# The last batches of a two-layer graph kernel: blocks in an order of their own on each engine

## What was changed

Slots up to 123 stay. In place of slots 124 to 133 each engine gets a function `drain` that lists the same blocks of the same batches in an order of its own. On SP, the loads of `adj` and `x_res` in it get waits for the last reader of the buffer. On DVE, `scores_mask`, which the loop uses too, gets one more wait.

```diff
-    LAST = B + 6
+    DRAIN = B - 4
...
-                for t in range(AFTER, LAST):
+                for t in range(AFTER, DRAIN):
                     slot(t)
+                drain()
...
+            def x_res_used(u):
+                sp.wait_ge(x2_made, u + 1)
+
+            def adj_used(u):
+                sp.wait_ge(scores_masked, u + 1)
+                sp.wait_ge(barred_made, u + 1)
...
 # PE, whole
+            def drain():
+                pair_turned(B - 4)
+                project_qk(B - 4, 2, qk_b_psum, qk_b_made)
+                context(B - 6, h_of=B - 10)
+                scores(B - 4)
+                edges(B - 8, values_of=B - 3)
+                project_qk(B - 4, 0, qk_a_psum, qk_a_made)
+                o_product(B - 6)
+                h_product(B - 9, context_of=B - 6)
+                scores(B - 3)
+                wh_product(B - 7)
+                values(B - 2, edges_of=B - 8)
+                context(B - 5, h_of=B - 9)
+                pair_turned(B - 3)
+                project_qk(B - 3, 0, qk_a_psum, qk_a_made)
+                o_product(B - 5)
+                edges(B - 7, values_of=B - 2)
+                h_product(B - 8, context_of=B - 5)
+                project_qk(B - 3, 2, qk_b_psum, qk_b_made)
+                wh_product(B - 6)
+                context(B - 4, h_of=B - 8)
+                values(B - 1, edges_of=B - 7)
+                scores(B - 2)
+                h_product(B - 7, context_of=B - 4)
+                o_product(B - 4)
+                edges(B - 6, values_of=B - 1)
+                scores(B - 1)
+                context(B - 3, h_of=B - 7)
+                wh_product(B - 5)
+                o_product(B - 3)
+                edges(B - 5, values_of=-1)
+                h_product(B - 6, context_of=B - 3)
+                wh_product(B - 4)
+                context(B - 2, h_of=B - 6)
+                o_product(B - 2)
+                h_product(B - 5, context_of=B - 2)
+                edges(B - 4, values_of=-1)
+                wh_product(B - 3)
+                context(B - 1, h_of=B - 5)
+                edges(B - 3, values_of=-1)
+                o_product(B - 1)
+                h_product(B - 4, context_of=B - 1)
+                wh_product(B - 2)
+                h_product(B - 3, context_of=-1)
+                edges(B - 2, values_of=-1)
+                wh_product(B - 1)
+                edges(B - 1, values_of=-1)
+                h_product(B - 2, context_of=-1)
+                h_product(B - 1, context_of=-1)
...
 # ACT, from its twelfth block on
+                probs_high(B - 4, 0)
+                att_high(B - 8)
+                norm_2_high(B - 6)
+                context_high(B - 5)
+                probs_high(B - 4, 1)
+                values_high(B - 2)
+                scores_exp(B - 3)
+                evacuate_qk(B - 3, 0, qk_a_psum, qk_a_lo_made, qk_a_made)
+                edges_relu(B - 7)
+                h_relu(B - 8)
+                h_exp(B - 8)
+                evacuate_qk(B - 3, 2, qk_b_psum, qk_b_lo_made, qk_b_made)
...
 # DVE, in scores_mask
                     dve.wait_ge(scores_psum, n(u + 1))
+                    if u >= 2:
+                        dve.wait_ge(p_lo_made, n(2 * (u - 1), 2 * TURNS))
...
 # DVE, the end of its drain
+                edges_leaky(B - 2)
+                edges_max(B - 2)
+                att_inverse(B - 2)
+                att_over_sum(B - 2)
+                elu_and_x(B - 3)
+                times_a(B - 1, 0)
+                times_a(B - 1, 1)
+                wh_low(B - 1)
+                edges_leaky(B - 1)
+                edges_max(B - 1)
+                att_inverse(B - 1)
+                att_over_sum(B - 1)
+                elu_and_x(B - 2)
+                elu_and_x(B - 1)
```

More of the change, by code:

```diff
@@ L238, in __call__, with run @@
                 return self.known[n, each]
-            def run(self, slot, before=None):
+            def run(self, slot, drain, before=None):
                 for t in range(FIRST_SLOT, LOOP_SLOT):
@@ L382, in slot @@
                 turn_h2(t - 2)
-            n.run(slot, before)
+            def drain():
+                probs_split(B - 5)
+                turn_probs(B - 5)
+                adj_used(B - 6)
+                load_adj(B - 2)
+                x_res_used(B - 7)
+                load_x_res(B - 3)
+                h2_split(B - 6)
+                turn_h2(B - 6)
+                probs_split(B - 4)
+                turn_probs(B - 4)
+                store_y(B - 10)
+                store_y(B - 9)
+                x_res_used(B - 6)
+                load_x_res(B - 2)
+                h2_split(B - 5)
+                turn_h2(B - 5)
+                adj_used(B - 5)
+                load_adj(B - 1)
+                x_res_used(B - 5)
+                load_x_res(B - 1)
+                store_y(B - 8)
+                probs_split(B - 3)
+                turn_probs(B - 3)
+                h2_split(B - 4)
+                turn_h2(B - 4)
+                probs_split(B - 2)
+                turn_probs(B - 2)
+                h2_split(B - 3)
+                turn_h2(B - 3)
+                store_y(B - 7)
+                probs_split(B - 1)
+                turn_probs(B - 1)
+                store_y(B - 6)
+                store_y(B - 5)
+                h2_split(B - 2)
+                turn_h2(B - 2)
+                h2_split(B - 1)
+                turn_h2(B - 1)
+                store_y(B - 4)
+                store_y(B - 3)
+                store_y(B - 2)
+                store_y(B - 1)
+            n.run(slot, drain, before)
             for j in range(2):
@@ L475, in slot, with drain @@
                 result(t - 5)
-            n.run(slot)
+            def drain():
+                probs_low(B - 5, 0)
+                probs_over_sum(B - 5, 1)
+                att_low(B - 9)
+                x_and_bias(B - 5)
+                probs_low(B - 5, 1)
+                x_and_bias(B - 4)
+                rstd_2(B - 6)
+                qk_low_a(B - 4)
+                probs_over_sum(B - 4, 0)
+                probs_over_sum(B - 4, 1)
+                qk_low_b(B - 4)
+                probs_low(B - 4, 0)
+                probs_low(B - 4, 1)
+                att_low(B - 8)
+                result(B - 9)
+                probs_over_sum(B - 3, 0)
+                rstd_2(B - 5)
+                probs_over_sum(B - 3, 1)
+                qk_low_a(B - 3)
+                result(B - 8)
+                qk_low_b(B - 3)
+                att_low(B - 7)
+                probs_low(B - 3, 0)
+                probs_low(B - 3, 1)
+                x_and_bias(B - 3)
+                rstd_2(B - 4)
+                probs_over_sum(B - 2, 0)
+                probs_over_sum(B - 2, 1)
+                probs_low(B - 2, 0)
+                probs_low(B - 2, 1)
+                att_low(B - 6)
+                result(B - 7)
+                rstd_2(B - 3)
+                probs_over_sum(B - 1, 0)
+                x_and_bias(B - 2)
+                probs_over_sum(B - 1, 1)
+                probs_low(B - 1, 0)
+                probs_low(B - 1, 1)
+                att_low(B - 5)
+                result(B - 6)
+                rstd_2(B - 2)
+                result(B - 5)
+                x_and_bias(B - 1)
+                att_low(B - 4)
+                rstd_2(B - 1)
+                att_low(B - 3)
+                result(B - 4)
+                result(B - 3)
+                att_low(B - 2)
+                att_low(B - 1)
+                result(B - 2)
+                result(B - 1)
+            n.run(slot, drain)
         @block.tensor
@@ L790, in slot, with drain @@
                 probs_high(t, 0)
-            n.run(slot, before)
+            def drain():
+                context_high(B - 6)
+                att_high(B - 9)
+                evacuate_qk(B - 4, 2, qk_b_psum, qk_b_lo_made, qk_b_made)
+                edges_relu(B - 8)
+                probs_high(B - 5, 1)
+                evacuate_qk(B - 4, 0, qk_a_psum, qk_a_lo_made, qk_a_made)
+                edges_exp(B - 8)
+                scores_exp(B - 4)
+                h_relu(B - 9)
+                h_exp(B - 9)
+                norm_2(B - 6)
+                wh_high(B - 7)
+                probs_high(B - 4, 0)
[10 more added lines that the diff above has]
+                evacuate_qk(B - 3, 2, qk_b_psum, qk_b_lo_made, qk_b_made)
+                edges_exp(B - 7)
+                norm_2(B - 5)
+                norm_2_high(B - 5)
+                wh_high(B - 6)
+                att_high(B - 7)
+                probs_high(B - 3, 0)
+                context_high(B - 4)
+                probs_high(B - 3, 1)
+                values_high(B - 1)
+                h_relu(B - 7)
+                h_exp(B - 7)
+                edges_relu(B - 6)
+                scores_exp(B - 2)
+                edges_exp(B - 6)
+                context_high(B - 3)
+                norm_2(B - 4)
+                norm_2_high(B - 4)
+                probs_high(B - 2, 0)
+                wh_high(B - 5)
```

(163 more changed lines are left out.)

## The computation

```python
# layer 0: attention with 8 heads, scores times 2*adj
h = jnp.maximum(_layernorm(x), 0.0)
q, k, v = proj(Wq, bq), proj(Wk, bk), proj(Wv, bv)
scores = jnp.einsum('bhqd,bhkd->bhqk', q, k) * SCALE * (adj + adj)
ctx = jnp.einsum('bhqk,bhkd->bhqd', softmax(scores), v)
x = x + ctx @ Wo.T + bo
# layer 1: graph attention
h = jnp.maximum(_layernorm(x), 0.0)
Wh = h @ W
e = leaky_relu(Wh @ a[:512] + (Wh @ a[512:]).T, 0.2)
attention = softmax(where(adj > 0.5, e, -9e15), axis=1)
x = x + elu(attention @ Wh)
```

## The kernel as it stood

| what | before |
|---|---|
| time, median of 3 runs | 2091.39 us (2089.25 to 2091.68) |
| the profiled execution's own time | 2086.68 us |
| its span in the profile | 2084.9 us |
| PE busy | 2011.3 us, 96% of the span |
| DVE busy | 1821.6 us, 87% |
| ACT busy | 1644.8 us, 79% |
| POOL busy | 1404.1 us, 67% |
| mean granted TensorE clock | 0.987 of full speed |

### One profiled run, no edit

One profiled execution on the slowest core, in us unless ns is written; L12 is line 12 of the kernel. 1 busy time (PEld: TensorE's weight loads), 2 busy tenths in 40 slices (PEclk: granted clock), 3 DMA queues, 4 the chain that ended last, 5 costly groups with the idle time before them and its releaser, 6 DMA issues.

```text
span 2084.9 us, 54364 instructions
## 1 busy us (share of the span) xinstructions
PE 2011.3 (96%) x17551; PEld 1287.5 (62%) x17551; DVE 1821.6 (87%) x4152; ACT 1644.8 (79%) x4491; POOL 1404.1 (67%) x1417
## 2 busy tenths in 40 slices
PE   5899999999999999999999999999999999999974
PEld 3566666666666666666666666666666666666641
DVE  8788988988988989889889889889899899898873
ACT  4688888888888888888888888888888888888762
POOL 2666767767767767767667677677677676676661
PEclk9999999999999999999999999999999999999996
DMA  5456555455555554554454554555555555545541
GB/s 179 98 112 136 113 121 131 118 121 125 119 121 124 119 128 117 119 133 113 120 134 113 122 130 119 121 125 119 123 122 119 128 117 120 134 112 123 109 90 44
DMA packets 611642, 249.91 MB, mean 120 GB/s; under 512 B 545040, under 2 KB 561424, under 8 KB 610960
## 3 DMA queue, kind: packets, MB, share of 16 engines
q1 hardware_dynamic: 611600, 249.39, 50.7%
HBM read 81.53 MB, written 33.55 MB: 55 GB/s over the span
## 4 chain that ended last, share of the span: by engine, by line
PE 95%; DVE 2%; issue 1%; DMA 1%; ACT 1%; POOL 0%; SPq 0%; POOLq 0%; ACTq 0%; DVEq 0%
PE ps_qk_a L505 5%; PE ps_o L505 5%; PE ps_qk_a L506 5%; PE ps_qk_a L508 5%; PE ps_whh L505 5%; PE ps_whh L506 5%; PE ps_whh L508 5%; PE ps_qk_b L505 5%; PE ps_o L506 5%; PE ps_qk_b L506 5%; PE ps_qk_b L508 5%; PE ps_o L508 5%; PE ps_v_edge L505 5%; PE ps_v_edge L506 5%; PE ps_v_edge L508 5%; PE ps_scores L547 5%
## 5 line engine op out<-in xcount | busy, mean ns | idle before, releaser
L454 POOL TENSOR_TENSOR rstd<-var_eps,minus_half 128x1 f32<-128x1 f32 x128 | 70.7, 552 | 579.0 <-DVE var_eps L902 579.0
L717 ACT ACTIVATE probs<-probs,neg_max 128x128 f32<-128x128 f32 x1024 | 398.4, 390 | 15.5 <-DVE neg_max L944 14.1
L446 POOL TENSOR_TENSOR p_parts<-probs,p_parts 128x512 f16<-128x512 f32 x256 | 351.9, 1375 | 1.5 <-ACT p_parts L742 1.3
L404 POOL TENSOR_TENSOR qk_lo<-qk,qk_hi 128x512 f16<-128x512 f32 x256 | 296.5, 1158 | 9.9 <-DVE qk_hi L895 9.9
L926 DVE CUSTOM_DVE_ANT_0 scrap<-ps_whh,a_row,undo 128x512 f32<-128x512 f32 x256 | 192.2, 751 | 125.8 <-ACT wh_hi L733 121.2
L433 POOL TENSOR_TENSOR probs<-probs,row_inv_scaled 128x512 f32<-128x512 f32 x256 | 273.5, 1068 | 2.8 <-DVE row_inv_scaled L1000 2.8
L733 ACT ACTIVATE wh_hi<-ps_whh 128x512 f16<-128x512 f32 x128 | 76.5, 598 | 228.8 <-PE ps_ctx_hout L508 227.4
L885 DVE TENSOR_TENSOR h_parts<-h,h_parts 128x512 f16<-128x512 f32 x256 | 192.6, 752 | 11.1 <-DVE stats L950 5.9
L505 PE MATMUL ps_o<-woT_lo,ctxT_hi 128*128 128x512 f16 x512 | 196.0, 383 | 6.0 <-DVE ctxT_lo L887 6.0
L505 PE MATMUL ps_whh<-w1T_lo,h2T 128*128 128x512 f16 x512 | 195.3, 381 | 6.6 <-DMA h2T<-h_parts 6.6
L506 PE MATMUL ps_o<-woT_hi,ctxT_lo 128*128 128x512 f16 x512 | 195.8, 382 | 0.0
(11 more groups left out here) (132 smaller groups left out, 6237.2 us busy)
## 6 DMA issues: line engine op xcount, KB each, us to landing
x_norm<-in_x SPq DMA_DIRECT2D x128, 256.0 KB, 3.0
x_res<-in_x SPq DMA_DIRECT2D x128, 256.0 KB, 2.8
out<-y SPq DMA_DIRECT2D x128, 256.0 KB, 2.2
adj_sb<-in_adj SPq DMA_DIRECT2D x128, 64.0 KB, 1.7
h1T<-h_parts SPq DMA_TRANSPOSE x128, 3.1
pT<-p_parts SPq DMA_TRANSPOSE x128, 4.5
h2T<-h_parts SPq DMA_TRANSPOSE x128, 3.4
w_raw<-in_WkT SPq DMA_DIRECT2D x1, 1024.0 KB, 4.9
```

Of the source, the lines that this page charges most:

```text
L404: nc.gpsimd.tensor_tensor(qk_lo[at], qk[:, f0:f0 + 2], qk_hi[at], ALU.subtract).then_inc(done, 1)
L446: nc.gpsimd.tensor_tensor(p_parts[:, 1, heads], probs[:, u % 2, heads], p_parts[:, 0, heads], ALU.subtract).then_inc(p_lo_made, 1)
L717: ins = nc.scalar.activation(probs[:, u % 2, h], probs[:, u % 2, h], ACT.Exp, bias=neg_max[:, u % 2, h:h + 1], accum_out=row_sum[:, u % 2, ...
```

## Expected

TensorE was taken to bound the steady slots and the fixed order the tail from 1964 us. The new tail was summed as 34 + 52 + 8 = 94 us against 121, a gain of 27 us: 2064 us, range 2052 to 2077.

## On the chip

Run time went down by 1.6%.

| what | before | after |
|---|---|---|
| time, median of 4 runs | 2091.53 us (2089.25 to 2091.83) | 2058.34 us (2058.11 to 2059.11) |
| ratio, 95% interval | | 0.9844 [0.9827, 0.9861] |
| the profiled execution's own time | 2086.68 us | 2058.20 us |
| its span | 2084.9 us | 2056.4 us |
| PE / DVE / ACT / POOL busy in the span | 2011.3 / 1821.6 / 1644.8 / 1404.1 us | 2002.4 / 1821.0 / 1637.5 / 1404.8 us |

The medians are 33.2 us apart, the two profiled spans 28.5 us; the profiled execution of before is faster than its median. The following is read from the two traces.

The account below looks back on a forecast made before the run.

Parts of the forecast that it names:

- the fixed order: Tail from 1964 us: said to set the time there instead of TensorE, over the last 121 us.
- Its picture: Old tail: each slot starts its block of every batch only when the slot before has passed that block on all engines.
- The second bound: New tail: VectorE alone needs 73.9 us, some 85 us with ends that cannot overlap.
- 34 us into the tail: Estimated start of the last batch's scores, argued from two ScalarE softmax blocks of 4.6 us and some 14 us other work.
- 52 for the batch's own path: Behind the last scores: exponentials, splits, two transposes, three products with evacuations, attention and store, estimated at 52 us.
- 8 for meeting others: Behind the last scores: 8 us more for the last batch meeting other batches.
- The predicted gain of 27 us: Whole tail: 94 us with the change against 121 us before.
- earlier scores: Tail up to the last batch's scores: 48 to 34 us, 14 us of the predicted gain.
- a denser rest: Tail behind the last batch's scores: 73 to 60 us, 13 us of the predicted gain.
- The strongest way to end slower: Score mask's added wait exceeds VectorE's 1.7 us room by 0.3 us in some 120 slots: about 2100 us; slower, chance 0.04.

## Afterwards

### Why the prediction was right

The main cause of the measured 33.2 us is the order itself. In the old tail ready blocks stood behind blocks of other batches that were still waiting. The costliest kind of wait there took 31.2 us on ScalarE, 15.7 on VectorE and 11.5 on TensorE; with the change it is 7.1, 3.3 and 5.2 us. With unused products in TensorE's idle gaps, which held its granted clock up in both kernels, the old order took 2080.05 us and the new one 2057.60: 22.5 us come from the order at equal clock. Most of the rest is TensorE's clock, which rises with the denser order: the unused products alone took 9.1 us off the old order (2089.14 to 2080.05 us), and off the new one 0.7, which is within its spread. That makes 22.5 + 9.1 - 0.7 = 30.9 us. The rest of the 33.2 is the scatter of the kernel before: its median was 2091.53 us beside the change, and 2089.14 us beside the old order with unused products.

**What bounds the kernel.** The prediction said that TensorE sets the pace up to 1964 us and the fixed order from there on. Up to 1964 us both traces agree. Behind that point the order is what cost the time, as VectorE's 74 us of work stayed while the tail shrank from 121 to 92.4 us. But in the new tail TensorE sets the pace for another 37 us: it is busy in all of the 36.9 us up to the last batch's scores. The prediction did not see that. Its picture that a slot begins each block only when the slot before has passed it on all engines is also stricter than the trace of before, where TensorE was still busy for 40.9 of the first 48 us of the tail. The second bound that it gave, 85 us for VectorE, was not reached.

**The sum.** It put the last batch's scores 34 us into the tail and 60 us behind them (52 for the batch's own path, 8 for meeting others), 94 us in all. The trace shows 36.9 and 55.5, together 92.4. So the direction and the main mechanism were right, and the two terms were mis-sized by 3 us too little and 4.5 us too much, which nearly cancel. That each came so close is in part luck. The 34 us were argued from ScalarE, with two blocks of 4.6 us and 14 us of other work; these make 23.2 us, and the step from there to 34 has no source. In the trace the stretch is TensorE's, full for 36.9 us, with ScalarE busy for 27.9. Of the 52 us, rows carried some 14 (the exponentials, the two halves of the split and two transposes); the rest was a round estimate. The predicted gain of 27 us stands against 28.5 us between the profiled spans.

**The size against the medians.** The predicted 2064 us is 5.7 us above the measured 2058.34. Of that, 1.5 us are the gain, and most of the rest is the time that it was taken off: the tail was read in a profiled execution of 2086.68 us, and the gain subtracted from a median of 2091.39. Executions of the old order differ by more than those of the new one. In 13 of them, timed beside two of the experiments, they took 2084.45 to 2091.60 us, those of 2088.86 us and more at a lower mean granted clock (0.985 against 0.987 or 0.988); the new order spread over 1 us. Where in the kernel the slower ones lose the time stays open, as no trace of a slower one is on record.

**The term that was missing.** The prediction saw the lowered clock in the old tail, but gave it no price. Holding the clock up was worth 9.1 us in the old order, and TensorE's busy time in the tail fell by 8.5 us with the change and the same products. The sum did not suffer, as it sized the new tail, where holding the clock up brought only 0.7 us.

**Where the gain sits.** The prediction counted on earlier scores and a denser rest in about equal parts, 14 us (48 to 34) and 13 us (73 to 60). The traces show 11 and 17.5. With slots 124 to 127 kept and only the later ones reordered, the last scores began as late as before (2012.04 against 2011.73 us), and the kernel took 2067.07 us, 22.1 us less than the kernel before beside it (2089.14 us). With only those four reordered the scores began at 2001.56 us, and the kernel took 2082.35 us, 6.8 us less. So the larger part is behind the last scores, where the engines had been idle most.

**The strongest way to end slower** was the wait added to the score mask in the loop. It cost nothing: a steady slot shows 13.79 us of VectorE after and 13.81 before, and TensorE stays busy throughout it (15.5 us of 15.5).

### What to carry to other kernels

A slot order that is right while one engine is full is not right for the end: once no new batches come, look for blocks of older batches that queue behind a wait of the last one, and give the end an order of its own on all engines together. Putting back the order of one engine alone, TensorE, cost 45.7 us (2104.05 against 2058.34 us) and ended slower than the kernel before, so TensorE's order and the others belong together; the other engines were not put back one by one. Price a tail in two pieces, by rows: up to the last batch's first own product by the engine that is still full there (here TensorE, 36.9 us of 36.9), and behind it by the last batch's path. Take the clock of the tail as a term of its own.

### What the runs showed of the hardware

A 512-column product took 0.38 us on the timeline at the full granted clock and 0.63 us in stretches at 0.50 of it (1.2 GHz), for instance in the output projection that began at 2027.44 us in the kernel before (0.50 from there to 2029.80 us), behind a wait of 3.5 us, 24 small products of the context and a wait of 1.05 us. The Trainium skill, "TensorE: Matmul & The Clock Gate", in "What's actually happening", says that the clock follows how busy the array has lately been. This case agrees: with unused products in the gaps of the old order the granted clock of the ten microseconds from 2050 us went from 0.71 to 1.00, and the kernel from 2089.14 to 2080.05 us.

The subtraction that makes the low half of `h_parts` on VectorE took 1.37 us at 2054.34 us in the kernel before, on the last batch's path, while GpSimd's output sum ran from 2053.90 us for 1.26 us; with the change the same step took 0.69 us, with GpSimd idle when it began at 2035.76 us. There it was GpSimd's subtraction `att_lo`, begun at 2036.00 us, that took 0.73 us, where the next one, at 2043.32 us, took 0.43. The Trainium skill, "SBUF — State Buffer", in "SBUF: two separate sides", says that VectorE instructions with two SBUF inputs and GpSimd instructions that read SBUF share a port pair under an exclusive lock, which goes to the one that starts first. These numbers fit that; no run here was made to test it.
